# Splitting key chunks 8 to 11 for the value product in three of four batches, with the rounding of the context moved to ScalarE

## The diff under test

In batches 1 to 3, chunks 8 to 11 (the third group) are also multiplied as three fp32r products of high and low parts; batch 0 keeps them whole, in memory taken from `x_bias`. Their split probabilities lie in one buffer each for high and low, not two by turns, so VectorE has a third subtraction for every tile from tile 2 on, ahead of the next tile's maxima. The context's high parts for batches 1 to 3 are made by ScalarE in three parts of four chunks: the third group's ahead of the copies of tile 2b, the first group's after the exponentials of tile 2b+1, and the second group's after `take_pc`. GpSimd keeps only the low parts, in the same order. In the values product the whole chunk 12 comes first, then 8 to 11, then 0 to 7; from b = 2 on the attention output product stands after chunk 12 and no longer after the fourth chunk. Several small buffers move to other memory to make room; those moves and the semaphores are mostly left out below.

```diff
     SPLIT_G = 2
     SPLIT_C = 4 * SPLIT_G
+    MORE_G = SPLIT_G + 1
+    MORE_C = 4 * MORE_G
     NG = -(-NCH // 4)
...
         probsT_hi = sb("probsT_hi", [P, 2, SPLIT_C, S], F32R)
         probsT_lo = sb("probsT_lo", [P, 2, SPLIT_C, S], F32R)
-        probsT = sb("probsT", [P, 2, NCH - SPLIT_C, S])
-        ctx_hi = sb("ctx_hi", [P, SPLIT_C, D], F32R)
-        ctx_lo = sb("ctx_lo", [P, SPLIT_C, D], F32R)
+        probsT = sb("probsT", [P, NCH - MORE_C, S])
+        probsT_third_hi = sb("probsT_third_hi", [P, MORE_C - SPLIT_C, S], F32R)
+        probsT_third_lo = sb("probsT_third_lo", [P, MORE_C - SPLIT_C, S], F32R)
+        ctx_hi = sb("ctx_hi", [P, MORE_C, D], F32R)
+        ctx_lo = sb("ctx_lo", [P, MORE_C, D], F32R)
         xn1T = sb("xn1T", [P, S])
...
         h_f = [ctx_sb[:, :, :, :].rearrange("p b c d -> p (b c d)")[:, past_gates:past_gates + HT],
                probs[:, 0, 2 * HT:3 * HT], probs[:, 1, 2 * HT:3 * HT]]
-        whole_chunks = probsT[:, 1, :, :].rearrange("p c q -> p (c q)")
-        x_whole, x_gated = whole_chunks[:, 0:HT], whole_chunks[:, HT:2 * HT]
+        x_bias_flat = x_bias[:, :, :].rearrange("p n d -> p (n d)")
+        x_whole, x_gated = ctxT_raw[:, 0:HT], ctxT_raw[:, HT:2 * HT]
+        first_third = x_bias_flat.rearrange("p (c q) -> p c q", q=S)
         xg_hi, xg_lo = ctxT_hi[:, 0, 0:HT], ctxT_hi[:, 0, HT:2 * HT]
-        moeT = probsT[:, 0, :, :].rearrange("p c q -> p (c q)")[:, 0:HT]
+        moeT = x_bias_flat[:, 0:HT]
         y_sb = x_sb[:, :, :].rearrange("p n d -> p (n d)")
...
         def probs_slot(t, g):
...
-            return ("probsT_both" if t == 0 and g < SPLIT_G else "probsT_split" if g < SPLIT_G else "probsT", t, g)
+            split = g < (MORE_G if t >= NJ else SPLIT_G)
+            return ("probsT_both" if t == 0 and split else "probsT_split" if split else "probsT", t, g)
...
             half, e, c = n // (E * FC), n // FC % E, n % FC
             return half, e, c
+
+        CONTEXT_PARTS = [SPLIT_G, *range(SPLIT_G)]
+
+        def context_count(b, n):
+
+            return (b - 1) * MORE_G + n + 1
...
                 normalise(1, xn2, x2[:, NJ * b:NJ * (b + 1), :], rstd2_ready, b + 1, xn2_ready)
...
-            def context_halves(b):
-                pool.wait_ge(ctx_loaded[b][0], 16)
+            def context_halves():
+                pool.wait_ge(ctx_loaded[0][0], 16)
                 for i in range(2):
                     c = slice(i * SPLIT_C // 2, (i + 1) * SPLIT_C // 2)
-                    if b >= 1:
-                        pool.wait_ge((pv_half, pv_done)[i], b)
-                    nc.gpsimd.tensor_copy(ctx_hi[:, c, :], ctx_sb[:, b % CTX_SLOTS, c, :]).then_inc(ctx_high, 1)
-                    pool.wait_ge(ctx_high, 2 * b + i + 1)
-                    nc.gpsimd.tensor_tensor(ctx_lo[:, c, :], ctx_sb[:, b % CTX_SLOTS, c, :], ctx_hi[:, c, :].bitcast(F32),
-                                            ALU.subtract).then_inc(ctx_low, 1)
+                    nc.gpsimd.tensor_copy(ctx_hi[:, c, :], ctx_sb[:, 0, c, :]).then_inc(ctx_first_high, 1)
+                    pool.wait_ge(ctx_first_high, i + 1)
+                    context_low(0, i, ctx_low)
+
+            def context_low(b, i, done):
+                c = slice(4 * i, 4 * i + 4)
+                nc.gpsimd.tensor_tensor(ctx_lo[:, c, :], ctx_sb[:, b % CTX_SLOTS, c, :], ctx_hi[:, c, :].bitcast(F32),
+                                        ALU.subtract).then_inc(done, 1)
+
+            def context_lows(b):
+                for n, i in enumerate(CONTEXT_PARTS):
+                    pool.wait_ge(ctx_high, context_count(b, n))
+                    context_low(b, i, ctx_low)
...
             ctxT_halves(1, 0)
             ctxT_halves(1, 1)
-            context_halves(0)
+            context_halves()
             router_halves()
...
                 if b + 2 < B:
                     ln1(b + 2)
-                context_halves(b)
+                context_lows(b)
             bias_x(B - 1)
...
                 b, j = t // NJ, t % NJ
                 n, rows = len(group_chunks(g)), chunk_rows(4 * g)
-                dst, c = (probsT_hi, 4 * g) if g < SPLIT_G else (probsT, 4 * g - SPLIT_C)
-                copy(dst[0:rows, b % 2, c:c + n, j * P:(j + 1) * P],
+                q = slice(j * P, (j + 1) * P)
+                if g < SPLIT_G:
+                    dst = probsT_hi[:, b % 2, 4 * g:4 * g + n, q]
+                elif s[0] == "probsT_split":
+                    dst = probsT_third_hi[:, :, q]
+                elif g == SPLIT_G:
+                    dst = first_third[:, :, q]
+                else:
+                    dst = probsT[0:rows, :, q]
+                copy(dst,
                      bank(s)[0:rows, 0:n * P].rearrange("p (c q) -> p c q", q=P), s)
...
                     act.wait_ge(filled, place[("attn", b - 1)] + 1)
                 nc.scalar.activation(pcT[:, :], acc[0][:, 0:S], ACT.Copy).then_inc(pc_copied, 1)
+
+            def context_high(b, i):
+                act.wait_ge(ctx_loaded[b][1 if i == SPLIT_G else 0], 32 if i == SPLIT_G else 16)
+                if i == SPLIT_G and b >= 2:
+                    act.wait_ge(pv_third, b - 1)
+                if i == 0:
+                    act.wait_ge(pv_half, b)
+                if i == 1:
+                    act.wait_ge(pv_done, b)
+                c = slice(4 * i, 4 * i + 4)
+                nc.scalar.activation(ctx_hi[:, c, :], ctx_sb[:, b % CTX_SLOTS, c, :], ACT.Copy).then_inc(ctx_high, 1)
...
                     take(("out_bias",))
                     copy(out_bias[:, :], bank(("out_bias",))[:, 0:D], ("out_bias",))
+                context_high(b, SPLIT_G)
                 for g in range(NG):
...
                     take_q(b + 1)
                 exp_half(2 * b + 1, 1)
+                context_high(b, 0)
                 if b + 1 == B:
...
                     take_xn2T(b - 2)
                 take_pc(b - 1)
+                context_high(b, 1)
...
                 dve.wait_ge(act_took, takes(s, "A"))
                 b, j = t // NJ, t % NJ
-                at = (slice(None), b % 2, slice(4 * g, 4 * g + 4), slice(j * P, (j + 1) * P))
-                nc.vector.tensor_tensor(probsT_lo[at], bank(s)[:, 0:4 * P].rearrange("p (c q) -> p c q", q=P),
-                                        probsT_hi[at].bitcast(F32), ALU.subtract).then_inc(dve_took, 1)
+                q = slice(j * P, (j + 1) * P)
+                if g < SPLIT_G:
+                    at = (slice(None), b % 2, slice(4 * g, 4 * g + 4), q)
+                    high, lower = probsT_hi[at].bitcast(F32), probsT_lo[at]
+                else:
+                    high, lower = probsT_third_hi[:, :, q].bitcast(F32), probsT_third_lo[:, :, q]
+                nc.vector.tensor_tensor(lower, bank(s)[:, 0:4 * P].rearrange("p (c q) -> p c q", q=P), high,
+                                        ALU.subtract).then_inc(dve_took, 1)
...
                 if b == 1:
                     maxima(2 * b)
-                for g in range(SPLIT_G):
+                for g in range(SPLIT_G if b == 1 else MORE_G):
                     probs_low(2 * b - 1, g)
...
                 if b >= 3:
                     take_logits(b - 3)
-                for g in range(SPLIT_G):
+                for g in range(MORE_G):
                     probs_low(2 * b, g)
...
                                         ALU.subtract).then_inc(hl_dve, 1)
...
-            for g in range(SPLIT_G):
+            for g in range(MORE_G):
                 probs_low(NT - 1, g)
...
                 ins.then_inc(scored, 1)
...
-            VALUE_ORDER = [*range(SPLIT_C, NCH), *range(SPLIT_C)]
+            VALUE_ORDER = [*range(MORE_C, NCH), *range(SPLIT_C, MORE_C), *range(SPLIT_C)]
...
                 for n in range(first, end):
                     c = VALUE_ORDER[n]
-                    if c == 0:
-                        pe.wait_ge(dve_took, takes(probs_slot(NJ * b + 1, SPLIT_G - 1), "D"))
-                    if c in (0, SPLIT_C // 2):
-                        pe.wait_ge(ctx_low, 2 * b + (2 if c else 1))
-                    if c < SPLIT_C:
-                        ins = matmul3(acc[0][:, 0:S], ctx_hi[:, c, :], ctx_lo[:, c, :], probsT_hi[:, b % 2, c, :],
-                                      probsT_lo[:, b % 2, c, :], first=(n == 0), last=(n == NCH - 1))
+                    split = c < (MORE_C if b else SPLIT_C)
+                    if c in (0, SPLIT_C // 2, SPLIT_C) and split:
+                        pe.wait_ge(dve_took, takes(probs_slot(NJ * b + 1, SPLIT_G if c == SPLIT_C else SPLIT_G - 1), "D"))
+                        pe.wait_ge(ctx_low, SPLIT_G + context_count(b, CONTEXT_PARTS.index(c // 4)) if b else c // 4 + 1)
+                    if split:
+                        p_hi, p_lo = (probsT_hi[:, b % 2, c, :], probsT_lo[:, b % 2, c, :]) if c < SPLIT_C else \
+                            (probsT_third_hi[:, c - SPLIT_C, :], probsT_third_lo[:, c - SPLIT_C, :])
```

(20 more changed lines are left out.)

## The program it belongs to

```python
def reference(x, ctx_1024, ...):            # x (4, 256, 128), ctx_1024 (4, 1601, 128), all float32
    x = x + xattn(ctx_1024, ctx_1024, layernorm(x), Wk, Wv, bv, Wq, bq, Wo, bo)
    x = x + ffn(layernorm(x), router_w, router_b, w1, w3, w2)
    return x

def xattn(k, v, q, ...):
    kp, vp, qp = k @ Wk.T, v @ Wv.T + bv, q @ Wq.T + bq
    probs = softmax(qp @ kp.T / sqrt(128))  # (4, 256, 1601)
    return (probs @ vp) @ Wo.T + bo

def ffn(x, ...):                            # 1024 tokens, 4 experts of width 512, top 2
    gates = normalised top-2 softmax of x @ router_w + router_b
    h = silu(x @ w1[e]) * (x @ w3[e])
    return sum over e of gates[:, e] * (h @ w2[e])
```

## Baseline

| quantity | before |
|---|---|
| time, median of 3 runs | 139.28 us (139.09 to 139.38) |
| time of the profiled execution | 139.18 us |
| its span | 137.4 us |
| PE busy | 133.8 us (97%) |
| PE weight load busy | 113.7 us (83%) |
| POOL busy | 99.3 us (72%) |
| DVE busy | 92.9 us (68%) |
| ACT busy | 82.8 us (60%) |
| granted TensorE clock | 1.00 |
| PE's share of the chain that ended last | 94% |

### Profiler output for the unedited kernel

The page is one execution under the profiler, slowest core; times in us unless marked ns, Lnnn a source line. Parts: engine busy times, 40 slices in busy tenths (PEclk is TensorE's granted clock), DMA queues, the critical chain, the costliest instruction groups (busy, mean ns, idle before and its releaser), DMA issues.

```text
span 137.4 us, 2335 instructions
## 1 busy us (share of the span) xinstructions
PE 133.8 (97%) x749; PEld 113.7 (83%) x749; DVE 92.9 (68%) x224; ACT 82.8 (60%) x171; POOL 99.3 (72%) x102
## 2 busy tenths in 40 slices
PE   7999999999999999999999999999999999999992
PEld 7665898998999899978987888888878888889991
DVE  1678893949973959148857687996946657386552
ACT  3327886593869367994256849836556365654650
POOL 2609999999799969599964946688678566656560
PEclk9999999999999999999999999999999999999999
DMA  4999499069100400520000821000006102000002
GB/s 128 275 332 409 121 340 382 26 192 321 45 5 2 153 0 5 149 80 0 0 0 7 321 92 44 2 0 0 0 7 246 62 0 76 0 0 5 0 0 76
DMA packets 7811, 13.41 MB, mean 98 GB/s; under 512 B 724, under 2 KB 4344, under 8 KB 7544
## 3 DMA queue, kind: packets, MB, share of 16 engines
q1 hardware_dynamic: 7800, 13.27, 28.6%
HBM read 12.73 MB, written 0.54 MB: 97 GB/s over the span
## 4 chain that ended last, share of the span: by engine, by line
PE 94%; ACT 2%; DVE 1%; issue 1%
PE scores L1142 11%; PE scores L1144 11%; PE scores L1143 11%; PE side L1167 8%; PE side L1142 7%; PE side L1144 7%; PE side L1143 7%; PE side L1254 7%; PE scores L1223 3%; PE scores L1224 3%; PE scores L1228 3%; PE side L1318 2%; PE side L1179 2%; PE scores L1195 2%; PE side L1265 1%
## 5 line engine op out<-in xcount | busy, mean ns | idle before, releaser
L530 POOL TENSOR_TENSOR probsT_lo<-probs,probsT_hi 128x512 fp32r<-128x512 f32 x20 | 25.7, 1283 | 13.7 <-ACT probsT_hi L689 13.7
L1142 PE MATMUL scores<-xn2T_hi,w_hi 128*128 128x512 f32 (+1 forms) x64 | 25.4, 396 | 0.0
L1144 PE MATMUL scores<-xn2T_hi,w_lo 128*128 128x512 f32 (+1 forms) x64 | 24.4, 381 | 0.0
L1143 PE MATMUL scores<-xn2T_lo,w_hi 128*128 128x512 f32 (+1 forms) x64 | 24.4, 381 | 0.0
L1037 DVE TENSOR_TENSOR probs<-scores,probs 128x512 f32<-128x512 f32 x20 | 13.8, 691 | 12.2 <-ACT probs L683 7.2
L689 ACT ACTIVATE probsT_hi<-probs 128x512 fp32r<-128x512 f32 x20 | 12.7, 634 | 15.5 <-DVE probs L1037 15.5
L530 POOL TENSOR_TENSOR probsT_lo<-ctx_sb,probsT_hi 128x512 fp32r<-128x512 f32 x10 | 13.5, 1346 | 7.7 <-ACT probsT_hi L689 7.7
L683 ACT ACTIVATE probs<-scores 128x512 f32<-128x512 f32 x31 | 18.1, 587 | 0.8 <-PE scores L1144 0.8
L1167 PE MATMUL side<-ident,probs 128*128 128x128 f32 (+1 forms) x104 | 14.1, 273 | 0.3 <-DVE probsT_lo L843 0.3
L1144 PEld LDWEIGHTS scores<-xn2T_hi,w_lo 128*128 128x128 f32 x64 | 12.0, 188 | 2.5
L584 ACT ACTIVATE probs<-scores,neg_max 128x577 f32<-128x577 f32 (+1 forms) x13 | 11.8, 915 | 3.7 <-DVE neg_max L797 3.7
(11 more groups left out here) (198 smaller groups left out, 334.4 us busy)
## 6 DMA issues: line engine op xcount, KB each, us to landing
w_raw<-in_w_dram SPq DMA_DIRECT2D x12, 256.0 KB, 2.9
ctx_sb<-in_ctx_dram SPq DMA_DIRECT2D x4, 512.0 KB, 6.7
ctx_sb<-gates_scratch SPq DMA_DIRECT2D x2, 1024.0 KB, 4.6
ctxT_raw<-in_ctxT_dram SPq DMA_DIRECT2D x3, 512.0 KB, 3.8
ctx_sb<-in_ctx_dram SPq DMA_DIRECT2D x4, 256.0 KB
ctxT_raw<-in_ctxT_dram SPq DMA_DIRECT2D x3, 289.0 KB, 4.2
x<-in_ctxT_dram SPq DMA_DIRECT2D x2, 256.0 KB, 4.4
out_dram<-x_sb SPq DMA_DIRECT2D x4, 128.0 KB, 1.7
```

The source lines that it names most:

```text
L530: nc.gpsimd.tensor_tensor(h_lo[:, n % 3, :], h_f[n % 3], h_hi[:, n % 3, :].bitcast(F32), ALU.subtract).then_inc(hl_done, 1)
L1142: nc.tensor.matmul(dst, lhs_hi, rhs_hi, start=first, stop=False)
L1143: nc.tensor.matmul(dst, lhs_hi, rhs_lo, start=False, stop=False)
L1144: return nc.tensor.matmul(dst, lhs_lo, rhs_hi, start=False, stop=last)
```

## Timing with the edit

New time over old: 1.0442, so slower.

The changed kernel takes 145.07 us (median of 5) against 139.09 us for the kernel before, measured beside it: a ratio of 1.0442, with a 95% interval of 1.0401 to 1.0482. The change makes the kernel about 6.0 us slower. The time lies above the range of the prediction.

What follows compares the result with a forecast made beforehand. TensorE, busy 97% of the span, was taken as the bound. Five 0.7 us stalls plus about 1.5 us of bank waits made 5.0 us, less 1.2 saved is 3.8, cut for overlap to plus 3.0: 142.3 us, range 139.8 to 144.4.

Steps and rivals of the forecast that it cites:

- Split chunks cost less on TensorE: In the values product: 0.36 us a split chunk against 0.46 us a whole one; twelve converted remove about 1.2 us.
- The maxima start later and use up the slack: VectorE's third subtraction puts maxima 1.6 us later against 0.86 us of slack: about 0.7 us stall at tiles 3 to 7.
- Bank waits behind delayed copies: ScalarE's roundings make copies about 1 us later, so fourth group's transposes wait for banks, above all tile 7: about 1.5 us.
- The discount for overlap: On the summed plus 3.8 us: a little taken off because the delays overlap, leaving plus 3.0 us.
- The way to the other side: ScalarE and VectorE keep ahead under PE's queued work; only the 1.2 us saving remains, about 138.1 us; faster given 0.12.

## Looking back

### Why the time is 6 us longer, and where the prediction went wrong

The main cause is a third subtraction on VectorE that stands ahead of the next tile's maxima, in a chain that feeds TensorE. In the changed kernel TensorE's first transposes of tiles 3 to 7 each wait for exponentials (3.2 us in sum), and the fourth group's transposes of tiles 3, 5 and 7 wait for a PSUM bank (2.6 us). With that subtraction left out, and TensorE's work unchanged, the kernel took 141.21 us instead of 145.07 us, the ratio to the kernel before fell from 1.0442 to 1.0109, and all five waits for exponentials were gone. (The edit also frees the third group's bank one step sooner, and it does not part the subtraction's time from its place.) With the subtraction kept but put behind the maxima for every second tile, three of the five waits went, and the kernel was 1.4 us faster than with only the roundings moved (142.49 against 143.9 us). The second cause is ScalarE's roundings of the context ahead of the copies of each batch's second tile (3, 5 and 7). Put behind those copies, they let the kernel take 143.9 us instead of 145.07. Alone, put into the kernel before, they cost 1.1 us (140.67 against 139.59 us), mostly in bank waits.

The chain is a loop: TensorE's first transposes of a tile, the first half of the next scores, the transposes of the third group behind them, ScalarE's copy of that group, VectorE's subtraction, the maxima, the exponentials, and TensorE's transposes of the next tile. From tile 2 to tile 3, on the timelines of PE, ACT and DVE of the changed kernel:

```profile
22.30 1.03 PE L1214 MATMUL side<-ident,probs 128*128 128x128 f32 x8
24.61 0.71 PE L1214 MATMUL side<-ident,probs 128*128 128x128 f32 x5
...
25.24 0.60 ACT L575 ACTIVATE probsT_third_hi<-side 128x512 fp32r<-128x512 f32 x1 [0.70 <-PE side L1214]
...
25.87 0.69 DVE L890 TENSOR_TENSOR probsT_third_lo<-side,probsT_third_hi 128x512 fp32r<-128x512 f32 x1 [1.01 <-ACT probsT_third_hi L575]
26.48 1.88 DVE L835 TENSOR_REDUCE row_max<-scores 128x1 f32<-128x1024 f32 x2
...
28.59 1.12 ACT L612 ACTIVATE probs<-scores,neg_max 128x1024 f32<-128x1024 f32 x1 [1.83 <-DVE neg_max L839]
...
29.93 1.07 PE L1214 MATMUL side<-ident,probs 128*128 128x128 f32 x8 [0.59 <-ACT probs L612]
```

VectorE is idle for 1.01 us until the third group is copied, subtracts for 0.6 us, and only then begins the maxima; the loop takes 7.63 us. A leg is the time from one tile's first transposes to the next tile's; TensorE's own work in a leg was 6.3 to 7.3 us in the kernel before. When the roundings were taken off ScalarE, or put behind the copies, four of the five legs still took 7.61 to 7.66 us, so the loop itself sets the pace there. This is why the tile stage took 4.8 us more for its five legs, and 1.2 us more was lost at tile 7's last transposes, where the two roundings delay the bank.

Point by point:

- **Split chunks cost less on TensorE: right.** The prediction took 0.46 us for a whole chunk and 0.36 us for a split one, and so 1.2 us for twelve. The stretches of value products shrank by 0.39, 0.40 and 0.28 us in the three batches (from the end of the scores to the next transposes, with waits taken out, and for the last batch behind the expert product), 1.07 us less in sum. But two of the three lie where TensorE waits for the loop, and there work taken from it that is no step of the loop only makes its waits longer.
- **The maxima start later and use up the slack (0.86 us at tile 4): right in mechanism, near in size.** The prediction put five stalls of 0.7 us at tiles 3 to 7, 3.5 us. They cost 0.74, 0.85, 0.74, 0.41 and 1.24 us between starts, 3.98 us.
- **Bank waits behind delayed copies: the term that was mis-sized.** It was put at 1.5 us, "above all for tile 7". Against the kernel before, the fourth group's transposes lost 0.86 us at tile 3, 0.77 us at tile 5 and 1.19 us at tile 7, together 2.8 us. This was the largest miss, 1.3 us. The estimate had the copies about 1 us later, by the two roundings alone. (It speaks of a new batch's first group; the copies are those of tiles 3, 5 and 7, each the second tile of its batch.) They came 2.3 us later at tile 3 (32.06 against 29.77 us), as the second part of the exponentials ahead of them stood 1.5 us later too (30.05 against 28.53 us). Neither cause gives the waits in full: without the third subtraction 1.7 us of bank waits were left, with the roundings behind the copies 0.4 us.
- **The discount for overlap: not borne out.** The prediction's terms made plus 3.8 us, and 0.8 us was taken off because the delays overlap. With the measured sizes, 3.98 + 2.82 - 1.07 makes 5.7 us, and the span grew by 5.8 us, so nothing is left to take off: exponential waits and bank waits alternate along one chain. This sum accounts for the changed kernel; it does not say what each wait gives back when its cause is removed. With the roundings behind the copies 2.2 us of bank waits went and the time fell by only 1.2 us, in part since the exponential waits grew from 3.2 to 3.4 us and a new wait of 0.6 us for a normalised tile came.
- **The way to the other side** (the late groups hide under queued scores and values) did not come about. It was to give 138.1 us; of the kernels run with the added split chunks the fastest, the one without the subtraction, took 141.21 us.

The direction was right, and the range was too low at its upper end by 0.7 us: the bank waits were put 1.3 us too low, the discount took 0.8 us, and the exponential stalls were put 0.5 us too low; the saving on TensorE was put 0.1 us too high.

Three things stay open. With the subtraction left out and the roundings on GpSimd the kernel still took 142.39 us; GpSimd's longer list is the likely reason, since in its trace, as with the same list and the subtraction kept, TensorE waited 1.3 us for a normalised tile and 0.8 or 0.6 us for low parts from GpSimd. An order in which the third subtraction stands behind the maxima for every tile was not tried. And the attention output product behind chunk 12, the single buffers and the moved memory were not tried alone.

The trace bears on two statements of the Trainium skill. The Trainium skill, "VectorE: DVE Perf Modes", the section on the TRN2 errata, gives 691 ns for a float32 `tensor_tensor` add of 512 elements. The third subtractions, 128x512 with one source in PSUM, had a mean of 686 ns, so the trace agrees within 1%; the instruction behind them starts 0.60 us after them. The Trainium skill, "Perfetto Trace Analysis", under Optimization Strategy, reads the same gap repeating on the engine that should be saturated as a possible lack of SBUF or PSUM for the next tile. Here the trace agrees for three of the eight new waits, 2.6 us for a bank; the five others, 3.2 us, repeat at every tile from 3 to 7 and were gone without VectorE's third subtraction.

### What to carry to other kernels

Where one engine is busy for 97% of the span, as here, the next thing to know is how long the loop of dependent steps beside it is; here it had 0.9 us of slack at tile 4, and one added step ahead of the maxima, 1.0 us of waiting for a copy and 0.6 us of subtracting, was enough to make it the pace. Once the loop is the pace, work saved on the busy engine outside the loop's own steps (here the value products) only lengthens its waits, and waits at different points of the loop can add up instead of hiding one another. An added step should stand behind the step on which the loop depends, but then look for what it empties: putting the subtraction behind the maxima for every second tile saved 1.4 us and moved 0.7 us of wait to the product that needed its bank.

### What the runs showed that was not expected

Moving 0.6 us roundings between ScalarE and GpSimd did not help in either direction: in the kernel before they cost 1.1 us on ScalarE, and in the changed kernel they gave nothing back on GpSimd (145.82 against 145.07 us). GpSimd's rounding and subtraction of three parts take 5.8 us a batch (three of 0.61 and three of 1.28 us, 64.08 to 69.9 in the last batch), and in the expert stage 2.0 us were lost (80.1 against 78.1 us from the second expert product on) where the freed ScalarE had gained 1.4 us ahead of it. A wait of TensorE costs more than its idle time: 0.85 us between starts for 0.69 us of idle, and 0.74 us for 0.59 us, as idle time is counted from the end of the record before and TensorE's records overlap.
